# Adding the expert biases of a mixture-of-experts layer with VectorE, in place of a thirteenth TensorE product

### Which function is being tuned?

```python
def _L1_ffn_ref(x, W_gate, b_gate, W_e, b_e):        # W_e: 8 x 512 x 512, b_e: 8 x 512
    logits = x @ W_gate + b_gate
    _, top_idx = jax.lax.top_k(logits, 2)
    y_all = jax.nn.relu(jnp.einsum('bsd,edh->bseh', x, W_e) + b_e)
    y = jnp.take_along_axis(y_all, top_idx[..., None], axis=2)
    return y.mean(axis=2)
...
x = x + _layernorm(_L1_ffn_ref(_layernorm(x), W_gate, b_gate, W_e, b_e))
```

### Which lines change?

The thirteenth product is left out. The biases are loaded once as f32, copied to all 128 partitions by one broadcast load (16 KB to a partition, 2 MB), which is issued during attention into space that held the projections' weights. For each tile and expert VectorE now reads the PSUM bank, multiplies by 1/256, adds the bias and writes f32 to a buffer of two slots (`expert_biased`); ScalarE applies the ReLU and the gate (now 0.5 or 0) from there, and VectorE adds as before (`expert_added`), one expert behind. The two loads of biases in the second block and their splitting into halves are gone.

```diff
--- before.py
+++ after.py
@@ -202,7 +202,9 @@
         o += 8 * K
         WOW = [grid(o, KC, D, F16), grid(o + 4 * K, KC, D, F16)]
         o += 8 * K
-        BE = at(o, NE * D, F16)
+        GW = [grid(o, KC, NE, F16), grid(o + KC * NE * 2, KC, NE, F16)]
+        o += KC * NE * 4
+        BEB = at(o, NE * D)
         o += 8 * K
         RN = NE + NE * R
         RW = [grid(o, KC, RN, F16), grid(o + KC * RN * 2, KC, RN, F16)]
@@ -215,8 +217,6 @@
         o += 2 * K
         VW = [grid(o, KC, HD, F16), grid(o + KC * HD * 2, KC, HD, F16)]
         o += KC * HD * 4
-        GW = [grid(o, KC, NE, F16), grid(o + KC * NE * 2, KC, NE, F16)]
-        o += KC * NE * 4
         assert o <= 199 * K
         HWF = grid(o, 2, P)
         o += K
@@ -281,6 +281,7 @@
             EW += [[EWQ[:, KC * (2 * i + h):KC * (2 * i + h + 1), b, :] for h in range(2)] for i in range(count)]
         YACC = grid(132 * K, 2, D)
         YE = grid(136 * K, 2, D)
+        YB = grid(152 * K, 2, D)
 
 
         psum = ctx.enter_context(nc.psum_tensor("psum", [P, 8, 512], F32))
@@ -370,12 +371,11 @@
 
         pieces = [("base", I["w_base"], KC * D, BW), ("router", I["w_rl"], KC * RN, RW), ("lorab", I["lora_b"], D, LBW),
                   ("bias", I["b_base"], D, BB), ("q", I["w_q"], KC * D, QW), ("k", I["w_k"], KC * P, KW),
-                  ("v", I["w_v"], KC * HD, VW), ("wo", I["w_o"], KC * D, WOW), ("gate", I["w_gate"], KC * NE, GW),
-                  ("be0", I["b_e"][:, 0:2048], 2048, BE[:, 0:2048]), ("be1", I["b_e"][:, 2048:4096], 2048, BE[:, 2048:4096])]
+                  ("v", I["w_v"], KC * HD, VW), ("wo", I["w_o"], KC * D, WOW), ("gate", I["w_gate"], KC * NE, GW)]
         pieces += [(f"e{e}", I["w_e"][e], KC * D, EW[e]) for e in range(NE)]
         NW = len(pieces) - NE
         N_FIRST = 4
-        piece_at = {0: [4], 2: [5], 3: [6], 4: [7, 8], 5: [9], 6: [10]}
+        piece_at = {0: [4], 2: [5], 3: [6], 4: [7, 8]}
         split_at = {30: [0], 32: [1], 34: [2], 35: [3], 37: [4], 38: [5]}
 
         def stage(i):
@@ -583,6 +583,9 @@
                 load_piece(NW + 1)
                 for tt in range(2, TT):
                     minus_max_rows(tt)
+                    if tt == 4:
+                        rings_p[1].wait_full(sp, ("v", 1))
+                        sp.dma_start(BEB, broadcast(I["b_e"], P)).then_inc(S("b_e_in"), 16)
             for i in range(NW + 2, NW + NE):
                 load_piece(i)
             for tt in range(TT):
@@ -808,15 +811,16 @@
                 t = s - 3
                 for e in range(NE if t >= 0 else 0):
                     i = t * (NE - 1) + e - 1
+                    k = t * NE + e
                     if e == 0:
                         act.wait_ge(S("gates"), t + 1)
                         if t >= 2:
                             act.wait_ge(S("Dyn"), t - 1)
                     elif i >= 2:
                         act.wait_ge(S("acc"), i - 1)
-                    ring_tail.wait_full(act, ("e", e, t))
-                    nc.scalar.activation(YE[:, i % 2, :] if e else YACC[:, t % 2, :], ring_tail.at(("e", e, t)),
-                                         ACT.Relu, scale=GS[:, t, e:e + 1]).then_inc(ring_tail.free(("e", e, t)), 1)
+                    ring_tail.wait_read(act, ("e", e, t))
+                    nc.scalar.activation(YE[:, i % 2, :] if e else YACC[:, t % 2, :], YB[:, k % 2, :],
+                                         ACT.Relu, scale=GS[:, t, e:e + 1]).then_inc(S("relu"), 1)
                     if e == 2 and t:
                         deviation("D", "y", t - 1, EPS)
             deviation("D", "y", TT - 1, EPS)
@@ -1180,8 +1184,27 @@
                 done(V.tensor_tensor(b_, b_, LT, ALU.mult))
                 done(V.tensor_tensor(a, a, b_, ALU.add))
                 done(V.tensor_reduce(rank, a, AX_X, ALU.add))
-                done(V.tensor_scalar(GS[:, tt, :], rank, 1.5, 0.5 / WSCALE, ALU.is_lt, ALU.mult))
+                done(V.tensor_scalar(GS[:, tt, :], rank, 1.5, 0.5, ALU.is_lt, ALU.mult))
                 V.tensor_copy(rank, GS[:, tt, :]).then_inc(S("gates"), 1)
+
+            def expert_biased(t, e):
+
+                k = t * NE + e
+                if k == 0:
+                    dve.wait_ge(S("b_e_in"), 16)
+                if k >= 2:
+                    dve.wait_ge(S("relu"), k - 1)
+                ring_tail.wait_full(dve, ("e", e, t))
+                V.scalar_tensor_tensor(out=YB[:, k % 2, :], in0=ring_tail.at(("e", e, t)), scalar=1 / WSCALE,
+                                       in1=BEB[:, D * e:D * e + D], op0=ALU.mult, op1=ALU.add).then_inc(ring_tail.free(("e", e, t)), 1)
+
+            def expert_added(t, e):
+
+                i = t * (NE - 1) + e - 1
+                dve.wait_ge(S("relu"), t * NE + e + 1)
+                if e > 1:
+                    dve.wait_ge(S("acc"), i)
+                V.tensor_tensor(YACC[:, t % 2, :], YACC[:, t % 2, :], YE[:, i % 2, :], ALU.add).then_inc(S("acc"), 1)
 
             def last(tt):
                 dve.wait_ge(S("acc"), (NE - 1) * (tt + 1))
@@ -1214,16 +1237,13 @@
                     split_expert(NE - 1)
                 t = s - 3
                 for e in range(NE if t >= 0 else 0):
-                    if e:
-                        i = t * (NE - 1) + e - 1
-                        ring_tail.wait_read(dve, ("e", e, t))
-                        if e == 1:
-                            ring_tail.wait_read(dve, ("e", 0, t))
-                        else:
-                            dve.wait_ge(S("acc"), i)
-                        V.tensor_tensor(YACC[:, t % 2, :], YACC[:, t % 2, :], YE[:, i % 2, :], ALU.add).then_inc(S("acc"), 1)
+                    expert_biased(t, e)
+                    if e >= 2:
+                        expert_added(t, e - 1)
                     if e == 2 and t:
                         last(t - 1)
+                if t >= 0:
+                    expert_added(t, NE - 1)
                 if 0 <= s - 2 < TT:
                     gate(s - 2)
             last(TT - 1)
@@ -1573,8 +1593,7 @@
                     key = ("e", e, t)
                     ring_tail.wait_free(pe, key)
                     product(ring_tail.at(key), [halves(XT, k, slice(P * t, P * t + P)) for k in range(KC)],
-                            [halves(EW[e], k, slice(0, D)) for k in range(KC)],
-                            [(ONES, BE[:, D * e:D * e + D])]).then_inc(ring_tail.full(key), 1)
+                            [halves(EW[e], k, slice(0, D)) for k in range(KC)]).then_inc(ring_tail.full(key), 1)
                 t = s - 2
                 if 0 <= t < TT:
                     key = ("z", t)
@@ -1678,7 +1697,7 @@
         "w_o": plain_rows(a["L1_attn_Wo"][:, perm]),
         "w_gate": rows(a["L1_ffn_W_gate"]), "b_gate": a["L1_ffn_b_gate"],
         "w_e": np.stack([rows(a["L1_ffn_W_e"][e][:, perm]) for e in range(NE)]),
-        "b_e": bias_rows(a["L1_ffn_b_e"][:, perm].reshape(-1)),
+        "b_e": a["L1_ffn_b_e"][:, perm].reshape(-1),
         "ident": np.eye(P, dtype=np.float32), "ident256": np.eye(P, dtype=np.float16) * np.float16(WSCALE),
         "ones_rows": ones_rows, "inv_k": np.tile((1.0 / np.arange(1, NE + 1)).astype(np.float32), (P, 1)),
         "before": np.tile(np.tril(np.ones((NE, NE), np.float32), -1).reshape(1, -1), (P, 1)),
```

### What does the profiler show before the change?

The page is one execution under the profiler, slowest core; times in us unless marked ns, Lnnn a source line. Parts: engine busy times, 40 slices in busy tenths (PEclk is TensorE's granted clock), DMA queues, the critical chain, the costliest instruction groups (busy, mean ns, idle before and its releaser), DMA issues.

```text
span 844.2 us, 10551 instructions
## 1 busy us (share of the span) xinstructions
PE 753.9 (89%) x4110; PEld 354.1 (42%) x4110; DVE 580.1 (69%) x1010; ACT 418.1 (50%) x573; POOL 5.6 (1%) x18
## 2 busy tenths in 40 slices
PE   0269999999999799899779899999969999999996
PEld 0134444444444355445545344333224444444442
DVE  6887989999965366755779676677858454555334
ACT  6978999999983212212102444545722222222222
POOL 0100000000000000000000000000000000000000
PEclk9779999999999899999859999999999999999999
DMA  9841312312603101148024700000520000000000
GB/s 330 250 123 42 113 63 75 98 54 73 162 16 135 67 2 51 50 94 138 0 26 88 169 3 2 2 2 2 200 100 1 1 13 13 13 14 0 13 14 26
DMA packets 23081, 55.60 MB, mean 66 GB/s; under 512 B 4328, under 2 KB 11816, under 8 KB 20632
## 3 DMA queue, kind: packets, MB, share of 16 engines
q1 hardware_dynamic: 22456, 51.89, 21.7%
q0 software_dynamic: 576, 3.03, 1.3%
HBM read 49.38 MB, written 5.54 MB: 65 GB/s over the span
## 4 chain that ended last, share of the span: by engine, by line
PE 77%; DVE 14%; ACT 3%; issue 3%; DMA 2%; SPq 0%; DVEq 0%; ACTq 0%
PE psum L1249 46%; PE psum L1440 7%; PE psum L1399 4%; PE psum L1522 4%; PE psum L1362 3%; DVE arena L1068 3%; DVE arena L869 3%; PE psum L1507 2%; PE psum L1240 2%; PE psum L1482 2%; ACT arena L638 2%; PE psum L1400 1%; PE psum L1279 1%; DMA arena<-in_w_q 1%; PE psum L1261 1%
## 5 line engine op out<-in xcount | busy, mean ns | idle before, releaser
L1249 PE MATMUL psum<-arena 128*128 128x512 f16 (+3 forms) x2096 | 413.4, 356 | 12.6 <-DVE arena L904 7.3
L1249 PEld LDWEIGHTS psum<-arena 128*128 128x128 f16 x2096 | 190.6, 99 | 231.7 <-issue 9.3
L638 ACT ACTIVATE arena<-arena 128x1024 f32<-128x1024 f32 x174 | 170.2, 1048 | 6.7 <-DVE arena L887 6.6
L1068 DVE TENSOR_REDUCE arena<-psum 128x1 f32<-128x512 f32 (+3 forms) x176 | 107.7, 638 | 42.0 <-PE psum L1400 40.4
L790 ACT ACTIVATE arena<-psum 128x1024 f32<-128x1024 f32 x80 | 80.6, 1023 | 68.3 <-PE psum L1509 35.9
L1224 DVE TENSOR_TENSOR arena<-arena 128x512 f32<-128x512 f32 x56 | 38.7, 691 | 87.5 <-ACT arena L818 87.2
L624 ACT ACTIVATE arena<-psum 128x512 f16<-128x512 f32 (+1 forms) x74 | 39.4, 560 | 107.8 <-PE psum L1362 45.7
L818 ACT ACTIVATE arena<-psum,arena 128x512 f32<-128x512 f32 x64 | 43.7, 686 | 94.0 <-PE psum L1249 91.2
L1399 PE MATMUL psum<-arena 80*128 80x128 f16 (+3 forms) x256 | 72.5, 323 | 10.0 <-DVE arena L1068 7.9
L869 DVE SCALAR_TENSOR_TENSOR arena<-psum,arena 128x512 f16<-128x512 f32 (+1 forms) x74 | 45.8, 642 | 50.4 <-ACT arena L624 50.4
L1440 PE MATMUL psum<-arena 128*128 128x512 f16 (+1 forms) x370 | 76.2, 358 | 0.0
(11 more groups left out here) (96 smaller groups left out, 617.4 us busy)
## 6 DMA issues: line engine op xcount, KB each, us to landing
arena<-in_w_e SPq DMA_DIRECT2D x8, 1024.0 KB, 4.9
arena<-in_codes_gu SPq DMA_DIRECT2D x14, 512.0 KB, 4.6
arena<-in_codes_attn SPq DMA_DIRECT2D x8, 512.0 KB, 11.8
arena<-in_x SPq DMA_DIRECT2D x4, 1024.0 KB, 7.6
arena<-q_half SPq DMA_DIRECT2D x32, 128.0 KB, 4.7
arena<-in_codes_down SPq DMA_DIRECT2D x7, 512.0 KB, 4.7
arena<-in_scales_down SPq DMA_DIRECT2D x14, 256.0 KB
arena<-in_b_e SPq DMA_DIRECT2D x2, 1024.0 KB, 5.7
```

The source lines that it names most:

```text
L638: nc.scalar.activation(WB[n % 8], WB[n % 8], ACT.Prelu, bias=bias, scale=scale, alpha=slope).then_inc(S("line"), 1)
L1068: V.tensor_reduce(MX[:, tt, h:h + g], ring.at(key)[:, 0:g * w].rearrange("p (g w) -> p g w", g=g), AX_X, ALU.max).then_inc(ring.free(key), 1)
L1249: ins = mm(dst, l, r, start=(i == 0), stop=(i == len(pairs) - 1))
```

### What were the times without the change?

| | before |
|---|---|
| time, median of 3 runs | 844.99 us (844.57 to 845.94) |
| time of the profiled execution | 846.3 us |
| span of its profile | 844.2 us |
| TensorE (PE) busy | 753.9 us (89%), 4,110 matmuls |
| VectorE (DVE) busy | 580.1 us (69%) |
| ScalarE (ACT) busy | 418.1 us (50%) |
| mean granted TensorE clock | 0.96 of full |
| the chain that ended last | PE 77%, DVE 14%, ACT 3%, issue 3%, DMA 2% |

### Did it help?

Run time went down by 1.5%.

| | before | after |
|---|---|---|
| time, median | 845.21 us (844.57 to 845.94, 4 runs) | 832.46 us (830.72 to 833.64, 4 runs) |
| span of the profile | 844.2 us | 830.7 us |
| PE busy | 753.9 us | 740.4 us |
| DVE busy | 580.1 us | 612.9 us |
| mean granted clock | 0.96 | 0.957 |

The ratio is 0.9847, with a 95% interval of 0.9828 to 0.9867: 12.75 us less, between 11.2 and 14.5 us.

What follows compares the result with a forecast made beforehand. The prediction took TensorE to bound the tail. Its terms, -13.8 for the matmuls, +0.8 for the operation at the end and -1.5 for the biases' split, summed to -14.5 us, giving 830.5 us, within 828.2 to 834.0 us.

Steps and rivals of the forecast that it cites:

- The matmuls, -13.8 us: In the tail, 64 matmuls fewer on TensorE, one per tile and expert, at 0.216 us each: 13.8 us saved.
- VectorE keeps up: In a tail step VectorE's work rises from 12.97 to 19.0 us, under TensorE's 24.5 us, so TensorE never waits.
- One operation more at the end, +0.8 us: At the very end, the chain ReLU, addition, normalization grows by one VectorE operation, costing 0.8 us.
- The split of the biases in the second block, -1.5 us: In the second block, removing the biases' 2.28 us low half from the chain ahead of TensorE saves about 1.5 us.
- The broadcast load, at nothing: The biases' broadcast load falls into attention, where nothing was expected to wait for it.
- The rival, VectorE falling behind the ring of eight banks: In the tail, VectorE sets the step at 26.5 us or more, not 26.2; near 848 us; slower by over 0.2%: 0.03.

### Why was the prediction right, and which term was mis-sized?

The forecast was 830.5 us, within 828.2 to 834.0; the time went from 845.21 to 832.46 us, a ratio of 0.9847 (0.9828 to 0.9867). The main cause of the gain is TensorE's 64 missing matmuls, and runs show it from both sides. From the first full step of the tail to the last matmul TensorE took 199.05 us before and 185.24 us with the change: 13.81 us, or 64 x 0.216 us. With a matmul of the same shape put back into each expert tile, and all else of the change kept, it took 199.05 us again and the kernel 844.80 us. With the thirteenth matmul merely left out of the old kernel, so that the biases are missing from its result and ScalarE empties the bank as before, it took 185.24 us and the kernel 832.18 us.

**The matmuls, -13.8 us: right.** The prediction priced 64 matmuls at 0.216 us each. They stood one after another on the engine that was busy for every microsecond of the tail, so each was worth its full issue interval. That interval comes from a stretch divided by its matmuls, and not from the mean duration of one in the list of groups (379 ns, since matmuls overlap). A full step was 25.34 us before and 23.61 us with eight matmuls fewer, without its transpositions: (25.34 - 23.61) / 8 = 0.216 us. The Trainium skill, page "TensorE: Matmul & The Clock Gate", section "Back-to-back issue gap", has about 216 ns for 512 columns as the gap of an isolated matmul at full clock, and about 131 ns as the sustained spacing in a stream of weight loads and matmuls. This is such a stream, as each matmul has its weight load: its spacing agrees with the first figure and not with the second, and the measurement decides.

**VectorE keeps up: right.** The prediction expected no wait of TensorE for VectorE, and there was none; VectorE waited for TensorE, for 37.5 us in the tail. Its busy time in a step went from about 13 to 17.93 us of TensorE's 24.48 us. The forecast was 19.0 us, at 0.75 us for an operation as the residual takes; one measured 0.69 us, and where operations stand close their records overlap (two of 0.69 us start 0.62 us apart). In the kernel that lacks both VectorE's new work and the thirteenth matmul, TensorE's 185.24 us are the same, so the new work costs nothing in the steps.

**One operation more at the end, +0.8 us: right.** Behind the last matmul the kernel needed 4.39 us before and 5.22 us after, with these pieces on the chain after the change:

```profile
823.13 0.70 DVE arena L1198
...
823.92 0.73 ACT arena L822
```

The new operation takes 0.70 us, its result reaches ScalarE 0.09 us later, and the ReLU, which now reads SBUF, is 0.03 us longer than the 0.70 us that it took from PSUM.

**The split of the biases in the second block, -1.5 us: mis-sized, it was worth 0.53 us.** In a step of the second block (the fifth, counted from 0) the prediction took a 2.28 us piece of VectorE, the low half of the biases, off the chain that ended last, allowed for the transposition and ScalarE's copy behind it, and counted the rest as gain. The step that failed is that the rest is gained in full. The chain shows only what ended last. Beside VectorE's piece TensorE was working through its own queue, a 12-matmul product, its bias, a transposition and five more matmuls, and in the changed kernel it came to the routed product 0.35 us earlier, no more. The first matmul behind the wait had also been longer (0.39 us, now 0.22 us), which makes 0.53 us in all: from that step's transpositions to the product behind the routed one, the three profiled kernels with the split need 8.70 us and the three without it 8.17 us. With the loads and the split put back into the changed kernel, the part of that step from its transpositions to the routed product took 7.88 us, against 7.52 us in the changed kernel and 7.87 us before, and the time did not rise (831.87 us). A row of the kernel before would have told it: TensorE's waits for `low` (L869), 340 to 360 us,

```profile
PE psum L1448 <- DVE arena L869: 2.8, 2, 2.5
```

are two, of 2.8 us in all; one, in the step ahead, is 2.5 us long, and 0.3 us is left for this one (0.4 us in a view of this step alone). The size of the gain goes by that wait, and not by the length of the piece.

**The broadcast load, at nothing: right.** It was issued at 511.7 us, during attention, and landed 7.4 us later. TensorE's waits between 505 and 580 us are the same in both kernels, 1.6 and 1.4 us for the two lines that wait.

**The rival, VectorE falling behind the ring of eight banks: did not come, but it was near.** With VectorE's new operation done twice in each expert tile TensorE still waited for nothing, but VectorE was 3.8 us late at the last bank, 9.57 us followed the last matmul instead of 5.22, and the kernel took 835.97 us. The prediction had argued that VectorE's sum in a step is below TensorE's step. That was enough for the change, but it is not the test: with the operation doubled the sum was 22.55 us, below 24.48 us, and yet VectorE's round took 24.99 us, as it also waits for ScalarE and between its own instructions. The room in the changed kernel was not 24.48 - 17.93 = 6.55 us of a step but the 4.9 us in which VectorE waited for TensorE, and 8 x 0.69 = 5.5 us more was too much.

The parts as they were measured, -13.81 + 0.83 - 0.53, make -13.5 us, or 831.7 us from 845.21. The median lies 0.8 us above that, inside the ratio's interval (11.2 to 14.5 us of gain). The time at which the tail begins varied from 635.7 to 638.3 us over six profiles, and not as the split would have it: it was earliest in the kernel with the split put back. What the runs can't tell is whether the split's 0.53 us reaches the end at all.

### What carries over to other kernels?

An instruction on a saturated engine is worth its issue interval, measured by dividing a gapless stretch by its count, and moving its work to an engine with idle time in the same step gives all of that back but for what the move adds behind the last instruction. A piece of another engine on the chain is worth only the wait that it causes: read the bottleneck's waits for it before counting its length. And before giving an engine more work in a pipeline with a deep ring, look at how long it waits for the bottleneck in a step: that, and not its idle time, is the room it has. Lateness that the ring hides can still be there behind the bottleneck's last instruction, and is then paid at the end.

### What did the runs show of the hardware that was not expected?

In the changed kernel a stretch of the second block ahead of the change's effect ran at the lower of TensorE's two clock levels (1.2 in place of 2.4 GHz), behind a wait of 2.3 us. The routed product of step 4 there:

```profile
343.28 0.61 PE psum L1468
343.89 0.43 PE psum L1469
344.31 0.43 PE psum L1470
344.74 6.51 PE psum L1460 x26
```

The same matmuls with the thirteenth product put back:

```profile
344.46 0.39 PE psum L1468
344.85 0.22 PE psum L1469
345.07 0.22 PE psum L1470
345.29 5.61 PE psum L1460 x26
```

They took 7.98 us in place of 6.44 us, 1.5 us more (here L1468 to L1470 are the routed product and L1460 the first block's last product). The changed kernel's windows show the clock at 0.50 from 344 to 345 us. From 342 to 352.1 us it was 0.83 in the changed kernel and in the old one without the thirteenth matmul, and 1.00 in the four others (the kernel before and the changed one with a thirteenth matmul, with the split, and with VectorE's operation twice), although TensorE had waited for 2.2 to 2.5 us in all six. So it goes neither with the change nor with the length of the wait. Over its whole span the changed kernel had mean granted clocks from 0.957 to 0.969 in its four executions. The Trainium skill, page "TensorE: Matmul & The Clock Gate", section "What's actually happening", says of a kernel's first matmuls that the number of them at the lower clock varies from run to run. The clocks of these executions fit that; the six profiles are of six kernels, one each, so at this place no run shows it of one kernel. Such a stretch, 1.5 us, is as large as the term of the prediction that was mis-sized.
